# Masked attention over 4096 rows: statistics of the key tiles 16 to 31 moved to earlier units on VectorE

**Profiler page.** How to read it: one execution, slowest core, us unless ns; L and a number is a source line. 1 busy time by engine, 2 the same in 40 slices (tenths; PEclk the granted TensorE clock), 3 DMA queues, 4 the chain that set the end, 5 groups by cost and what they waited for, 6 DMA issues and landing times.

```text
span 242.1 us, 3127 instructions; the slowest of 8 cores (238.4 to 242.1 us)
## 1 busy us (share of the span) xinstructions
PE 226.0 (93%) x1042; PEld 106.4 (44%) x1042; DVE 155.6 (64%) x326; ACT 105.4 (44%) x181; POOL 53.8 (22%) x128
## 2 busy tenths in 40 slices
PE   7999999999998989999773999999999999889993
PEld 6122256664443434444221444444444444345672
DVE  0086476949999619968892568585294966662643
ACT  3309595076739304094962282293816404050000
POOL 1027100050080000868455321653000000000000
PEclk9999979999999999999996799999999999999999
DMA  4899989999989988669999629549564363413201
GB/s 117 143 374 318 175 175 282 165 275 309 211 210 243 177 147 245 101 128 137 247 194 205 162 41 218 96 136 184 110 122 122 107 108 152 87 27 59 83 36 57
DMA packets 73951, 39.26 MB, mean 162 GB/s; under 512 B 68048, under 2 KB 68304, under 8 KB 72912
## 3 DMA queue, kind: packets, MB, share of 16 engines
q1 hardware_dynamic: 73936, 39.07, 72.8%
HBM read 21.24 MB, written 1.05 MB: 92 GB/s over the span
## 4 chain that ended last, share of the span: by engine, by line
PE 64%; DVE 16%; ACT 4%; DMA 4%; issue 4%; POOL 3%; SPq 2%; ACTq 0%
PE z_bank L459 22%; PE o_bank L472 19%; PE z_bank L418 7%; PE z_bank L498 4%; DVE s_buf L802 4%; DMA hT<-h_all 3%; DVE stats L739 3%; DVE s_buf L788 3%; PE o_bank L441 3%; PE ht_bank L441 2%; DVE mask L796 2%; SPq L298 2%; PE ht_bank L427 2%; DMA hT<-wq 2%; ACT r_buf L606 2%
## 5 line engine op out<-in xcount | busy, mean ns | idle before, releaser
L459 PE MATMUL z_bank<-hT,g_pair 128*128 128x512 f16 x384 | 88.2, 387 | 7.3 <-DMA hT<-h_all 7.3
L472 PE MATMUL o_bank<-h_all,pT 128*128 128x512 f16 (+1 forms) x384 | 82.9, 373 | 1.7 <-DMA pT<-p_pair 1.7
L459 PEld LDWEIGHTS z_bank<-hT,g_pair 128*128 128x128 f16 x384 | 37.6, 99 | 55.4 <-issue 13.1
L472 PEld LDWEIGHTS o_bank<-h_all,pT 128*128 128x128 f16 x384 | 37.5, 98 | 44.6 <-DMA pT<-p_pair 2.8
L640 ACT ACTIVATE s_buf<-s_buf,exp_bias,kappa 128x1024 f32<-128x1024 f32 x16 | 19.8, 1239 | 61.4 <-DVE neg_exp_bias L810 61.4
L788 DVE SCALAR_TENSOR_TENSOR s_buf<-z_bank,q_bias,adj_buf 128x512 f32<-128x512 f32 x32 | 23.5, 747 | 30.0 <-PE z_bank L459 29.9
L739 DVE BATCH_NORM_STATS2 stats<-h_all 128x6 f32<-128x512 f32 x32 | 20.4, 683 | 12.9 <-DMA h_all<-x 12.6
L385 POOL TENSOR_TENSOR newton<-rstd 128x4 f32<-128x4 f32 x24 | 8.4, 351 | 85.3 <-DVE rstd L732 84.0
L815 DVE TENSOR_TENSOR p_pair<-s_buf,p_pair 128x1024 f16<-128x1024 f32 x16 | 19.6, 1224 | 9.6 <-ACT p_pair L651 9.6
L397 POOL TENSOR_TENSOR h_all<-r_buf,h_all 128x512 f16<-128x512 f32 x16 | 20.3, 1269 | 20.2 <-ACT h_all L618 20.0
L606 ACT ACTIVATE r_buf<-h_all,shift,rstd 128x512 f32<-128x512 f32 x16 | 12.9, 808 | 20.0 <-POOL shift L393 20.0
(11 more groups left out here) (108 smaller groups left out, 191.8 us busy)
## 6 DMA issues: line engine op xcount, KB each, us to landing
adj_buf<-adj_t SPq DMA_DIRECT2D x16, 512.0 KB, 5.1
h_all<-x SPq DMA_DIRECT2D x7, 1024.0 KB, 12.3
hT<-wk SPq DMA_DIRECT2D x4, 256.0 KB, 7.5
hT<-wq SPq DMA_DIRECT2D x4, 256.0 KB, 8.0
h_all<-x SPq DMA_DIRECT2D x4, 256.0 KB, 9.3
wv_all<-wv_t SPq DMA_DIRECT2D x1, 1024.0 KB, 9.0
wv_all<-x SPq DMA_DIRECT2D x1, 1024.0 KB, 5.6
out<-wv_all SPq DMA_DIRECT2D x3, 256.0 KB, 2.8
```

The lines of the kernel that those rows point to most:

```text
L459: mm = pe.matmul(z_bank[i % Z_BANKS][:, :], g_pair[:, b, k, c * P:(c + 1) * P], hT[:, k_group % 2, half, a, k, :], start=(k == 0 and m == ...
L472: mm = pe.matmul(bank[:, cols], pT[n % 2][:, b, j, :], h_pair[:, GROUP_TILES * k_group + j, a, cols], start=(j == 0 and m == 0), stop=(j = ...
```

**Starting point.**

- time, median of 2 runs: 245.3 us (243.55 to 247.05)
- the profiled execution: time, span: 243.89 us, 242.1 us
- PE busy: 226.0 us (93%)
- DVE, ACT, POOL busy: 155.6, 105.4, 53.8 us
- chain that ended last: PE 64%, DVE 16%, ACT 4%, DMA 4%, issue 4%
- granted clock, 125.0 to 130.7 us: 0.84
- granted clock, 130.7 to 136.0 us: 0.53
- granted clock, 136 to 205 us: 1.00
- load of wv, 1024 KB: 9.0 us from issue to landing

**Computes.**

```python
def _layernorm(x, axis=-1, eps=1e-05):
    m = jnp.mean(x, axis=axis, keepdims=True)
    v = jnp.var(x, axis=axis, keepdims=True)
    return (x - m) / jnp.sqrt(v + eps)

def _L0_gnn_ref(sent_embed, adj_tensor, W_q, b_q, W_k, b_k, W_v, b_v):
    q = sent_embed @ W_q.T + b_q
    k = sent_embed @ W_k.T + b_k
    v = sent_embed @ W_v.T + b_v
    scale = 1.0 / math.sqrt(sent_embed.shape[-1])
    z = scale * (q @ k.T)
    spare_z = z * adj_tensor
    spare_z = jnp.where(spare_z == 0.0, jnp.asarray(-10000.0, spare_z.dtype), spare_z)
    attn = jax.nn.softmax(spare_z, axis=1)
    out = attn @ v
    return jax.nn.relu(out)

h = jnp.maximum(_layernorm(x, axis=-1), 0.0)      # x is 4096 x 512, float32
x = x + _L0_gnn_ref(h, adj, W_q, b_q, W_k, b_k, W_v, b_v)
```

**Patch.** Unit 4 gets on DVE, between its two evacuations, the statistics and moments of all of the tiles 16 to 23. The tiles 24 to 31 get theirs in units 5 to 8, two in each, with moments in units 6 and 8. POOL computes the roots of tiles 20 to 23 ahead of the lower halves of 16 to 18. The table LOW_IN, which orders ACT (relu and upper half, after the exponential of the unit before) and SP (transposes), moves the tiles 16 to 19 to unit 4, 20 and 21 to unit 5, 22 and 23 to unit 6. ACT takes 16 to 19 before the exponential of unit 4.

```diff
--- before.py
+++ after.py
@@ -50,10 +50,9 @@
 HI, LO = 0, 1
 
 ROOTS = tuple(range(t, t + QUAD) for t in range(0, TILES, QUAD))
-STATS_IN = {4: range(16, 20), 5: range(20, 24)}
-STATS_IN.update({n: range(12 + 2 * n, 14 + 2 * n) for n in range(6, 10)})
-ROOTS_IN = {4: 4, 5: 5, 7: 6, 9: 7}
-LOW_IN = {5: (16, 17, 18), 6: (19, 20), 7: (21, 22, 23)}
+STATS_IN = {n: range(14 + 2 * n, 16 + 2 * n) for n in range(5, 9)}
+ROOTS_IN = {6: 6, 8: 7}
+LOW_IN = {4: (16, 17, 18, 19), 5: (20, 21), 6: (22, 23)}
 LOW_IN.update({n: (8 + 2 * n, 9 + 2 * n) for n in range(8, 12)})
 DVE_RECTIFIED = (1, 3)
 POOL_LOW_FROM = 16
@@ -396,12 +395,9 @@
                 pool.wait_ge(h_hi_ready, t + 1)
                 gp.tensor_tensor(h_pair[:, t, LO, :], r_of(t), h_pair[:, t, HI, :], ALU.subtract).then_inc(pool_lo_ready, 1)
 
-            for b in range(5):
+            for b in range(6):
                 roots(b)
-            for t in range(16, 19):
-                low_h(t)
-            roots(5)
-            for t in range(19, 24):
+            for t in range(16, 24):
                 low_h(t)
             roots(6)
             for t in range(24, 28):
@@ -704,6 +700,10 @@
             high_p(3)
 
             for n in range(QT, UNITS):
+                if n == QT:
+                    for t in LOW_IN[n]:
+                        rectify(t)
+                        high_h(t)
                 exp(n)
                 high_p(n)
                 find_fade(n)
@@ -969,6 +969,12 @@
 
             for n in range(QT, UNITS):
                 evacuate(n, 0)
+                if n == QT:
+
+                    for b in (4, 5):
+                        for t in ROOTS[b]:
+                            row_stats(t)
+                        moments(b)
                 evacuate(n, 1)
                 find_bias(n)
                 add_o(n - 3)
```

**Forecast.** TensorE's fixed order of matmuls was taken to set the end: 9.7 us of old stops and low clock saved, less 4.4 us for a new stop and clock, so 245.3 - 5.3 = 240.0 us, range 235.5 to 244.5.

**After the run.** About level: a run takes 0.42% less time than it did.

The kernel after takes 242.43 us, median of 43 runs (the kernel before 243.79 us, median of 42 runs measured beside it). The ratio is 0.9958, with a 95% interval of 0.9939 to 0.9976: faster by 1.0 us (243.79 x 0.0042), which is clear of noise but far under 2%. The ratio leaves out the few runs in which a part of the chip ran at a lower clock, so it is not the quotient of the two medians. The forecast was a gain of 5.3 us. The profiled execution took 241.84 us, with a span of 240.0 us.

A forecast was written before the change was run, and what follows sets the result against it.

The forecast's parts named there:

- Eight statistics fit into DVE's idle time in unit 4: Before unit 4's second evacuation, DVE idles 7.24 us; two times four statistics with moments, about 6.1 us, fit and delay nothing.
- Both old stops close: TensorE's stops of 1.75 us for pT at 115.7 us and 5.41 us for hT of tiles 20 to 23 both close.
- What they were worth: TensorE's two old stops plus about 2.5 us of low clock behind the second: together 9.7 us saved.
- The load of wv ahead of p makes a new stop: TensorE waits for unit 4's transposed p behind tiles 16 to 19 and wv: 3 to 6 us, taken as 4 us.
- The steps up to the issue: Exponential of unit 4 about 2 us later, GpSimd's roots ending near 94.5 us, transpose of p starting near 102.5 us.
- forecast range of 108 to 111 us: When unit 4's transpose of p lands with wv ahead of it; TensorE wants it at 105.17 us.
- The clock after the stop: Low clock on TensorE along with the new stop in unit 4: perhaps half a microsecond on average.
- The sum: Whole kernel: 9.7 - 4.4 = 5.3 us gained, so 245.3 - 5.3 = 240.0 us.

**Why the prediction was wrong.**

The main cause of the small gain: the change moved the load of wv (1 MB) from a stretch in which the queue was otherwise idle (in the kernel before it issued nothing more from 88.5 to 97.99 us) to directly in front of the transpose of p of unit 4. In the changed kernel that transpose landed 9.4 us after its issue, and TensorE stood for 6.26 us and then ran 24 matmuls in 7.36 instead of 5.34 us. With nothing but the load put back to its early place the transpose landed in 4.5 us, the stop was 0.69 us, and the kernel took 235.34 us, 7.1 us under the 242.43 us of the change as made; against the kernel before, measured beside each, the ratio went from 0.9958 to 0.9685.

**Eight statistics fit into DVE's idle time in unit 4: right.** DVE's idle time before the second evacuation of unit 4 was 7.24 us and is 0.57 us now. With the statistics moved and the tiles 16 to 23 left in their old units of ScalarE and the queue, the kernel took 235.67 us, so the statistics cost nothing there. They alone bring nearly all of the gain: the stop for transposed tiles 20 to 23 shrank from 5.41 to 1.66 us, with no slow block behind it.

**Both old stops close: right.** The stops of 1.75 us for pT and 5.41 us for hT, and the slow block behind the second, are gone. They were TensorE's waits for transposed p of unit 5 and for transposed tiles 20 to 23. The roots for tiles 20 to 23 start at 89.09 us instead of 108.47 us.

**What they were worth: a little too high.** The two stops and the slow block were put at 9.7 us, read from the slowest core. On the mean of eight cores the kernel before lost 8.9 us there; the 1.75 us stop was 0.92 us or less on the others. (Lost is here the time from weigh(3) to weigh(6) on TensorE over its six blocks of 5.18 us at full clock.)

**The load of wv ahead of p makes a new stop: right in kind, and its size was the step that failed.** The prediction named this stop, TensorE waiting for the transpose of p of unit 4 behind the load, and took 4 us of stop and 0.5 us of clock, 4.4 us in all. The profiled core shows 6.26 us and 7.36 - 5.34 = 2.0 us, 8.3 us in all; the mean loss of eight cores is 8.1 us. The steps up to the issue held: the exponential of unit 4 came 1.8 us later (2 us forecast), GpSimd's roots ended at 94.1 us (94.5), and the issue of p began at 101.56 us (102.5). The landing at 110.9 us lies in the forecast range of 108 to 111 us, but by luck: from a start at 102.5 us that range allows 5.5 to 8.5 us from issue to landing, and 9.4 us were measured (8.0 to 10.0 us on the eight cores), with the issue 0.9 us earlier than forecast. The sum then took a stop of 4 us out of 3 to 6 us.

On the slowest core the stop is made up like this: the landing took 5.0 us longer than before (9.4 against 4.4 us), the issue began 3.6 us later (101.56 against 97.99 us), and TensorE was ready 0.6 us earlier (104.5 against 105.17 us); 2.8 us of slack, which the kernel before had there, go off. That is 6.4 us, and 6.26 us were measured. The later issue had used up the slack, so the price of the load fell on TensorE in full.

Pairs of runs that differ in the place of the load alone give its price for the landing, as means of eight cores: 8.8 against 4.5 us with the transposes of the tiles 16 to 19 issued in front of p, as in the changed kernel, and 8.0 against 4.5 us with these four issued behind p. So 1 MB ahead cost this transpose 3.5 to 4.3 us, and the four transposes in front added under 0.1 us without the load and 0.8 us with it. In the whole kernel the late load cost 7.1 us with the four in front of p (242.43 against 235.34 us) and 3.8 us with p first (243.39 against 239.62 us).

A rule of the Trainium skill bears on this ("DMA: Bandwidth & Descriptors", section "Queues, rings and completion order"): on each DMA engine, descriptors of one ring are consumed in the order of the ring. All transfers of this kernel go through one queue, and by that rule the transpose cannot be started ahead of the megabyte in front of it. The traces agree: in the changed kernel the load landed at 109.1 us and the transpose behind it at 110.9 us. No run issued the load from another queue, so how much of the delay is the order in the queue, and how much the load's use of the same DMA engines, is not shown.

**The clock after the stop: too low.** The prediction knew that 5.41 us of idleness was followed by 12 matmuls in 5.14 us, about 2.5 us lost, and yet put 0.5 us on a stop of 4 us. In the changed kernel, slowest core, the granted clock was 0.54 from 108.0 to 111.0 us and 0.71 from 111.0 to 118.0 us; in steps of 1 us it was 0.50 from 109 to 115 us and 1.00 again from 116 us. All eight cores paid between 1.4 and 2.7 us behind their stops of 4.4 to 6.6 us (blocks of 6.70 to 8.02 us instead of 5.34 us). The stop of 0.69 us, with the load in its early place, cost none.

The Trainium skill ("TensorE: Matmul & The Clock Gate", section "What's actually happening") says that the gate has a warm state of 2.4 GHz for a busy array and a cold one of 1.2 GHz for one that has been idle. The traces agree: 12 matmuls took 5.14 us behind the long stop of the kernel before and 2.75 us where the clock was full; 0.50 and 1.00 are the two levels, and 0.71 is the mean of a stretch that holds both.

**The sum.** The forecast was 9.7 - 4.4 = 5.3 us. By the measured sizes it is 8.9 - 8.1 = 0.8 us, and 1.0 us was measured. Of the error of 4.5 us between the two sums, 0.8 us are the old stops and 3.7 us the new one: on the mean of eight cores TensorE stood for 5.7 us instead of 4, and the slow block behind it cost 2.3 us instead of 0.5. The measured 242.43 us still lies between 235.5 and 244.5 us, but that is no support for the sum: the forecast also started from 245.3 us, the median of two runs, which 42 runs put at 243.79 us.

**What to carry to other kernels.**

When a change brings work forward, list what else hangs on the same step of the program: here the load of wv was written behind the tiles of unit 4 and went with them, from a stretch in which the queue was otherwise idle to the place just ahead of the one transfer that TensorE was about to wait for. Keep big loads without a deadline out of the stretch in front of a transfer with one; where landing time has little slack (here 2.8 us: landed at 102.4 us before, wanted at 105.17 us), a single megabyte can cost what the whole change gains. How much of it reached the kernel's time differed with the order around it: with p issued ahead of the four tiles the same load cost 3.8 us, with p behind them, where the slack was used up, 7.1 us. And when a stop is forecast, add up issue, landing and the moment at which the waiting engine is ready, and add the clock that a stop of that length is seen to cost in the same trace.

**What the runs showed of the hardware.**

- A DMA transpose of p (4.4 us to land) took 8.5 us with a 1 MB load issued directly ahead of it (7.1 to 9.0 us on the eight cores), and the queue's issue of it stretched from 1.8 to 6.3 us. What stands behind it in the queue is late too: in two runs that differ in the place of this load alone, the issue of the next transposes began at 106.00 us and at 99.89 us.
- POOL's small operations kept their 0.20 us while DVE ran statistics and moments (85.6 to 88.4 us), but one took 1.25 us under DVE's maximum reduction, which ran for 1.28 us from 90.78 us:

```profile
87.27 0.19 POOL L388 TENSOR_SCALAR newton<-newton 128x4 f32<-128x4 f32 x1
...
90.88 1.25 POOL L386 TENSOR_TENSOR newton<-newton,var_eps 128x4 f32<-128x4 f32 x1
```

- Stops of 2 to 4 us in the same place cost the clock on some cores and not on others. With the load early and the transpose of p of unit 4 issued ahead of the four tiles, a stop of 2.24 us was followed by a block of 7.04 us on core 0 (granted clock 0.76 from 115 to 122 us), and one of 2.93 us by a block of 5.35 us on core 3 (1.00 from 115 to 120 us).
